# A second layer-norm output turned through memory and VectorE's 32x32 blocks instead of by TensorE

## The chip, the cores and the metric

The kernel runs on one core of a Trainium2 chip (8 cores, one program on one of them here). The metric is device time of one execution in microseconds. An engine name stands as in the profile: PE is TensorE, DVE is VectorE, ACT is ScalarE, POOL is GpSimd, SP is SyncE, which only issues the transfers.

## The reference

One transformer layer in fp32 on x of shape (8, 512, 256), with 16 heads of 16 channels. The feed-forward part is a router that picks 384 of the 512 tokens of each batch.

```
x = x + attention(layernorm(x))       # q, k, v = xn Wq^T, xn Wk^T, xn Wv^T
                                      # w = sigmoid(q k^T / 4); w = w / (sum(w) + 1e-6)
                                      # y = (w v) Wo^T
x = x + ffn(layernorm(x))             # xn2 = layernorm(x)
                                      # scores = xn2 . w_router; top 384 tokens of each batch
                                      # chosen tokens: gelu(xn2 w_block); others: xn2
```

## The kernel before

Tokens of a batch lie on the 128 partitions, in four chunks of 256 channels. All projections need the channels on the partitions, so each normed x has to be turned. Products are made of fp32r parts: an operand is split in a high part (a cast, by ACT) and a low part (a difference, by DVE), and a product is three passes (`PASSES`) by two channel chunks.

A step b works on several batches at once: attention of batch b, projections of batch b + 1, and the rest (output projection y, second norm, router, block product, gelu, output) of batch b - 1. Steps -1, 0, 1, then a loop over 2 to 5, then 6, 7 (the last, in halves of the queries) and 8 (the tail) are written by `run_steps`.

PE goes through a step in eight quads (`QUADS`). In each it runs the scores of two units, the weighted sum of the quad before, the scores of two more units, and then the jobs of `QUAD_JOBS` (lines 59 to 68) for this quad: q and k projections (`qk`), the output projection (`y`), turns of the first and second normed x (`nt`, `xt`), the turn of the router's scores (`sc`), the block product (`h`) and values (`v`). The third number of a job is the batch it works for, relative to b. Each job writes one of three PSUM banks (`MISC_BANKS`) and waits until the bank's last user has been read (`last_user`, line 326). Each engine's program is a fixed order written by hand, in a function `step` of its own; engines meet by semaphores alone.

From batch 2 on the first normed x isn't turned by PE: SP writes it to memory (`blocks_to_memory`), reads it back so that 32-token blocks lie with their channels in place (`blocks_from_memory`), DVE turns 32x32 blocks (`turn_blocks`, line 1118), ACT makes the high part (`hi_blocks`) and DVE the low part (`lo_blocks`). The second normed x (xn2, made by `norm_2`, line 1143) is turned by eight PE transposes (`transposes`, line 500, jobs `xt` in quad 4) into two PSUM banks, from which ACT (`hi_part`) and DVE (`lo_part`, line 1157) make xn2_t. Block product `h` is in quad 5, both halves one after the other, 24 matmuls.

Other functions that matter: `stats_2` (line 1135: residual, statistics, row statistics of both halves at once), `router` (1149), `count_higher` and `choose` (1255, 1271: how many scores are higher), `gelu_arg` and `gelu` (1279, 1284), `normalise` (1199: attention output of a group, which must empty the one bank of weighted sums), `take_values` (1225). On POOL: `inverse_root` (1629), `lo_attention` (1633), `residual_base` (1639, two operations in each of two calls), `output` (1650). On SP: `spill` and `stack` carry q and k through memory into their stacked layout, `load_x` brings x of batch b + 2.

Of the kernel before, what the change touches and what calls it, by code (L numbers as in the profile page):

```python
# [26 lines left out]
P = 128  # L27
# [43 lines left out]
EARLY_JOBS = [(quad, kind, i, m % MISC_BANKS, off) for m, (quad, kind, i, off) in enumerate(JOB_LIST)]  # L71
BANK = {(kind, i): bank for _, kind, i, bank, _ in EARLY_JOBS}
assert len(EARLY_JOBS) % MISC_BANKS == 0
# [3 lines left out]
JOBS = [job for job in EARLY_JOBS if job[1] != "nt"]  # L77
# [21 lines left out]
def jobs_of(step):  # L99
# [7 lines left out]
    if step == 0:  # L107
# [4 lines left out]
        ahead.insert([job[0] > 5 for job in ahead].index(True), (5, "qk", 2, third[3], 1))  # L112
# [5 lines left out]
    if step == LAST:  # L118
        return [(quad, k, i, LAST_XT if (k, i) == ("xt", 1) else bank, off) for quad, k, i, bank, off in JOBS if off == -1]
    if step == LAST - 1:  # L120

        return JOBS + [(QUADS - 1, k, i, bank, 1) for _, k, i, bank, _ in early]
# [21 lines left out]
def layer(nc, x, wq_t, wk_t, wv_t, wo_t, w_router, w_block, out):  # L144
    parts = nc.dram_tensor("qk_parts", (4 * PARTS + 2, P, S), F32, kind="Internal").ap()
    xn_d = nc.dram_tensor("xn_blocks", (P, TC, H), F32, kind="Internal").ap()
    x_d = x.rearrange("b (s p) h -> b p s h", p=P)
    out_d = out.rearrange("b (s p) h -> b p s h", p=P)

    with ExitStack() as ctx:  # L150
# [72 lines left out]
        x_loaded = sem("x_loaded")  # L223
        turned = sem("turned")
        blocks_out = sem("blocks_out")
        blocks_in = sem("blocks_in")
        blocks_turned = sem("blocks_turned")
        spilled = [sem(f"spilled{i}") for i in range(2)]
# [66 lines left out]

        READY_WEIGHTS = {"qk": 2, "v": 3, "y": 4, "h": 5}
# [44 lines left out]
        def run_steps(eng, step):  # L341

            def flags(b):
                return {off: has(b, off) for off in (-1, 0, 1, 2)}
# [9 lines left out]
        def _(sp):  # L354
# [5 lines left out]
            for i, (_, w_d) in enumerate(WEIGHTS):  # L360
                sp.dma_start(raw[i], w_d.rearrange("(c p) o -> p c o", p=P)).then_inc(weight_in[i], 16)
            sp.dma_start(wr[:, :], w_router.rearrange("(a h) -> a h", a=1).broadcast_to([P, H])).then_inc(wr_in, 16)
# [20 lines left out]
            def stack(value, half):  # L383

                sp.wait_ge(spilled[half], value["spilled", half])
                for g in (2 * half, 2 * half + 1):
# [19 lines left out]
            def blocks_to_memory(value):  # L406

                if value["turned"] is not None:
                    sp.wait_ge(blocks_turned, value["turned"])
# [12 lines left out]
            def values(b, on):  # L422
# [23 lines left out]
                if on[-1]:  # L446
                    value["out", 0], value["out", 1] = nth(b - 1, 2, 0), nth(b - 1, 2, 1)
# [1314 lines left out]
```

## Time and profile before

| | |
|---|---|
| median of 3 runs | 375.75 us (375.56 to 375.78) |
| profiled execution | 375.79 us, its span 374.0 us |
| granted PE clock, mean | 0.998 |
| PE busy | 361.2 us (97%) |
| PE weight loads busy | 205.2 us (55%) |
| ACT busy | 314.5 us (84%) |
| DVE busy | 285.2 us (76%) |
| POOL busy | 88.7 us (24%) |
| DMA queue of SP | 60.96 MB, 64.6% of 16 engines |

Busy time is the sum over the instructions of an engine, with register, branch and wait instructions left out. A share of the whole span mixes stages; a steady step and its own rows say more. The chain of waits follows back from the last instruction to what released each one: an engine on it without a break is the one that sets the time there.

### The profile page before, as it was taken

To read this page: it belongs to the slowest core of one execution; us is meant where nothing else is said; L and a number is where in the kernel's file an instruction comes from. 1 tells how busy PE (TensorE), PEld (TensorE's weight loads), DVE (VectorE), ACT (ScalarE), POOL (GpSimd) and SP (SyncE) were. 2 spreads that over 40 slices of the span, in tenths; PEclk is the share of its full clock that TensorE was granted. 3 is DMA by queue.
4 is the path that set the end of the run, shared out by engine and by line. 5 is a ranking of instruction groups with operands and counts; after the bars stand their busy time and mean duration, and the time that the engine had idled before them with its cause. 6 is when DMAs were issued, how large, how long until landed. Compare 5 with 4: busy or idle time off the path is not lost.

```text
span 374.0 us, 7919 instructions
## 1 busy us (share of the span) xinstructions
PE 361.2 (97%) x2680; PEld 205.2 (55%) x2680; DVE 285.2 (76%) x877; ACT 314.5 (84%) x393; POOL 88.7 (24%) x86
## 2 busy tenths in 40 slices
PE   7999999999999999999999999999999999999982
PEld 7754454545554465546555465446545566557672
DVE  5974345689957998579958898579967895579897
ACT  4578988989889998889888998889989997898871
POOL 4010011012711063111810054110820144010234
PEclk9999999999999999999999999999999999999999
DMA  6479385795958775695848786596948576830011
GB/s 213 166 199 176 115 202 131 223 204 156 202 193 183 188 168 174 202 191 172 212 147 206 169 192 192 175 181 184 194 155 221 129 176 176 215 56 4 1 58 56
DMA packets 44072, 61.27 MB, mean 164 GB/s; under 512 B 15952, under 2 KB 29136, under 8 KB 44048
## 3 DMA queue, kind: packets, MB, share of 16 engines
q1 hardware_dynamic: 44048, 60.96, 64.6%
q8 instruction: 14, 0.23, 0.3%
q14 instruction: 10, 0.08, 0.1%
HBM read 36.83 MB, written 24.12 MB: 163 GB/s over the span
## 4 chain that ended last, share of the span: by engine, by line
PE 85%; DVE 7%; ACT 3%; DMA 1%; issue 1%; SPq 0%; POOL 0%; DVEq 0%; ACTq 0%
PE ps_m L518 29%; PE ps_o L660 27%; PE ps_s L637 19%; PE ps_o L709 4%; PE ps_s L687 3%; ACT pr L884 2%; PE ps_m L503 2%; DMA pr<-in_L_attn_Wk 1%; PE ps_m L602 1%; DVE split L1184 1%; PE ps_m L612 1%; DVE qk_st L1195 1%; DVE higher L1397 1%; PE ps_m L722 0%; DVE xn L1378 0%
## 5 line engine op out<-in xcount | busy, mean ns | idle before, releaser
L884 ACT ACTIVATE pr<-ps_s 128x1024 f32<-128x1024 f32 x256 | 248.9, 1029 | 32.4 <-PE ps_s L637 27.4
L660 PE MATMUL ps_o<-pr,v_x 128*32 128x512 f32 x896 | 107.9, 598 | 0.2 <-DVE v_in L1237 0.2
L637 PE MATMUL ps_s<-qk_st 48*128 48x512 f32 x448 | 84.4, 451 | 0.8 <-ACT pr L884 0.6
L637 PEld LDWEIGHTS ps_s<-qk_st 48*128 48x128 f32 x448 | 36.7, 184 | 63.2 <-ACT pr L884 48.2
L660 PEld LDWEIGHTS ps_o<-pr,v_x 128*32 128x32 f32 x896 | 23.3, 109 | 49.4 <-issue 48.2
L1636 POOL TENSOR_TENSOR att_t<-att,att_t 128x512 fp32r<-128x512 f32 x13 | 16.7, 1288 | 128.1 <-ACT att_t L877 128.1
L1631 POOL TENSOR_TENSOR rstd<-ve,minus_half 128x4 f32<-128x4 f32 x14 | 14.2, 1014 | 120.0 <-DVE ve L1064 120.0
L1167 DVE TENSOR_TENSOR split<-ps_m,split 128x512 fp32r<-128x512 f32 x32 | 22.0, 687 | 17.4 <-ACT split L870 17.4
L1209 DVE STREAM_TRANSPOSE o_x<-ps_o 128x512 f32<-128x512 f32 x28 | 20.0, 714 | 10.7 <-PE ps_o L660 10.7
L518 PE MATMUL ps_m<-wv,xn_t 128*128 128x256 f32 x192 | 26.9, 289 | 0.0
L518 PEld LDWEIGHTS ps_m<-wv,xn_t 128*128 128x128 f32 x192 | 23.6, 188 | 5.7 <-issue 5.7
L518 PE MATMUL ps_m<-xn_t,wq 128*128 128x512 f32 x90 | 24.8, 410 | 0.0
L518 PE MATMUL ps_m<-xn_t,wk 128*128 128x512 f32 x90 | 24.2, 404 | 0.0
L518 PE MATMUL ps_m<-wo,att_t 128*128 128x256 f32 x168 | 23.7, 290 | 0.1
L870 ACT CAST split<-ps_m 128x512 fp32r<-128x512 f32 x32 | 19.1, 596 | 5.3 <-PE ps_m L518 4.5
L518 PEld LDWEIGHTS ps_m<-wo,att_t 128*128 128x128 f32 x168 | 20.9, 188 | 4.7 <-issue 4.6
L1125 DVE STREAM_TRANSPOSE xn_c<-xn_b 128x512 f32<-128x512 f32 x12 | 7.8, 690 | 16.9 <-DMA xn_b<-xn_blocks 16.9
L518 PEld LDWEIGHTS ps_m<-xn_t,wq 128*128 128x128 f32 x90 | 15.7, 188 | 7.5 <-issue 4.9
L1659 POOL TENSOR_TENSOR y_out<-base,h_out 128x512 f32<-128x512 f32 x14 | 18.0, 1291 | 4.8 <-DVE att_t L1351 4.8
L518 PE MATMUL ps_m<-wb,xn_t 128*128 128x256 f32 x144 | 18.8, 286 | 0.0
L518 PEld LDWEIGHTS ps_m<-xn_t,wk 128*128 128x128 f32 x90 | 16.2, 188 | 4.2 <-issue 1.0
L518 PEld LDWEIGHTS ps_m<-wb,xn_t 128*128 128x128 f32 x144 | 17.6, 188 | 1.6 <-issue 1.6
(142 smaller groups left out, 497.9 us busy)
## 6 DMA issues: line engine op xcount, KB each, us to landing
qk_st<-qk_parts SPq DMA_DIRECT2D x62, 256.0 KB, 4.7
qk_parts<-split SPq DMA_DIRECT2D x28, 512.0 KB, 3.4
qk_st<-qk_parts SPq DMA_DIRECT2D x62, 128.0 KB, 5.9
out<-y_out SPq DMA_DIRECT2D x15, 256.0 KB, 3.1
x_in<-in_L_attn_x SPq DMA_DIRECT2D x7, 512.0 KB, 8.8
x<-in_L_attn_x SPq DMA_DIRECT2D x7, 512.0 KB, 3.8
xn_blocks<-xn SPq DMA_DIRECT2D x6, 512.0 KB, 2.6
xn_b<-xn_blocks SPq DMA_DIRECT2D x24, 128.0 KB, 3.4
```

Source lines behind the costliest of these rows:

```text
L518: mm = nc.tensor.matmul(ps_out, left(l, c), right(r, c), start=c == 0 and n == 0, stop=c == HC - 1 and n == len(PASSES) - 1)
L637: mm = nc.tensor.matmul(ps_s[:, n % 2, tile * S:(tile + 1) * S], k_st[rows, pair, kc * P:(kc + 1) * P], q_st[rows, pair, :], start=True, s ...
L660: mm = nc.tensor.matmul(ps_o[j * VW:(j + 1) * VW, :], v_x[:, kc, GROUP * g + j, :], pr[:, p, kk, j, :], start=kc == 0, stop=kc == TC - 1)
L687: mm = nc.tensor.matmul(ps_s[:, n % 2, first:first + Q], k_st[rows, 2 * g + pair, kc * P:(kc + 1) * P], q_st[rows, 2 * g + pair, half * Q: ...
L709: mm = nc.tensor.matmul(ps_o[j * VW:(j + 1) * VW, 0:Q], v_x[:, kc, GROUP * g + j, :], weights[:, j % 2, j // 2, :], start=kc == 0, stop=kc ...
L870: nc.scalar.copy(split_part(i, 0), ps_m[bank_of("qk", i, b)][:, :]).then_inc(part1, 1)
L884: nc.scalar.activation(pr[:, r % 2, kk, 2 * pair:2 * pair + 2, :].rearrange("p j q -> p (j q)"), ps_s[:, n % 2, :], ACT.Sigmoid, scale=SCA ...
L1167: nc.vector.tensor_tensor(split_part(i, 1), ps_m[bank_of("qk", i, b)][:, :], split_part(i, 0).bitcast(F32), ALU.subtract).then_inc(taken[" ...
L1209: nc.vector.transpose(o_x[:, :, :].rearrange("p c w -> p (c w)"), ps_o[:, :]).then_inc(o_turned, 1)
L1631: nc.gpsimd.tensor_tensor(rstd[:, :], ve[:, :], minus_half[:, :], ALU.pow).then_inc(rstd_done, 1)
L1636: nc.gpsimd.tensor_tensor(att_t[:, 1, i, :], att[:, i, :], att_t[:, 0, i, :].bitcast(F32), ALU.subtract).then_inc(att_lo, 1)
L1659: nc.gpsimd.tensor_tensor(y_out[:, chunks, :], base[:, chunks, :], h_out[:, chunks, :], ALU.add).then_inc(out_ready, 1)
```

## The change

The second normed x of batches 0 to 5 takes the way through memory. xn2 of a batch is written and read back in two halves of its tokens (`rows_to_memory`, `rows_from_memory`), turned by DVE in the same buffers as the first x (`turn_rows`), split by ACT (`hi_rows`) and DVE (`lo_rows`, from xn_c and xn2_t, both in SBUF). `stats_2`, the root and `norm_2` go by halves. The jobs `xt` stay in the last step alone. `h` moves from quad 5 to 6, `v` 0 from 6 to 5; in the last step `h` stays in quad 5. The banks of v and h are now named (`OWN_BANK`). In step 6 the third and fourth qk job of batch 7 move from quad 7 to 5 and 6. The rows of the block weights are loaded in another order, to match the block layout; for the last two batches, which are turned by PE, eight transfers lay them out again in xn_b. SP stacks group 3 later, loads x of b + 2 later, and writes a batch's output one step later. On DVE the gelu's second half stands behind the norm and values of the following batches; on POOL the root of batch b + 2 is ahead of the outputs.

```diff
@@ QUAD_JOBS
+    (("v", 0, 1),),
     (("h", 0, -1), ("h", 1, -1)),
-    (("v", 0, 1),),
     (("v", 1, 1),),
...
+LAST_QUAD = {"h": 5}
+OWN_BANK = {("v", 0): 1, ("h", 0): 2, ("h", 1): 0, ("v", 1): 1}
-JOBS = [job for job in EARLY_JOBS if job[1] != "nt"]
+JOBS = [job for job in EARLY_JOBS if job[1] not in ("nt", "xt")]
...
-        return JOBS + [(QUADS - 1, k, i, bank, 1) for _, k, i, bank, _ in early]
+        second = [(5 + m, k, i, bank, 1) for m, (_, k, i, bank, _) in enumerate(early)]
+        return sorted(second + JOBS, key=lambda job: job[0])
@@ SP
+            def weights_in_halves():
+                sp.wait_ge(rows_turned, nth(LAST - 2, 2, 1))
+                sp.wait_ge(weight_lo, READY_WEIGHTS["h"])
+                for c in range(HC):
+                    for q in range(P // BLOCK):
+                        g = 2 * c + q // 2
+                        sp.dma_start(last_wb[q * BLOCK:(q + 1) * BLOCK, :, c, :].bitcast(F32),
+                                     wb[g * BLOCK:(g + 1) * BLOCK, :, q % 2, :].bitcast(F32)).then_inc(last_wb_in, 16)
+            def rows_to_memory(value, i):
+                own = slice(2 * i, 2 * i + 2)
+                sp.wait_ge(ln2_done, value["normed2", i])
+                sp.dma_start(xn2_d.rearrange("(t p) h -> p t h", p=P)[:, own], xn2[:, own, :]).then_inc(rows_out, 16)
+            def rows_from_memory(value, i):
+                sp.wait_ge(rows_out, value["rows_out", i])
+                if i == 0:
+                    sp.wait_ge(blocks_turned, value["turned"])
+                own = slice(i * BLOCKS // 2, (i + 1) * BLOCKS // 2)
+                by_row = xn2_d.rearrange("(s j) h -> j s h", j=BLOCK)
+                for g in range(P // BLOCK):
+                    width = HC * BLOCK
+                    sp.dma_start(xn_b[g * BLOCK:(g + 1) * BLOCK, own, :],
+                                 by_row[:, own, g * width:(g + 1) * width]).then_inc(rows_in, 16)
...
+                if on[-2] and not is_last(b):
+                    finished(b, value)
...
-                    stack(value, 1)
+                    stack(value, 1, range(1) if on[1] and on[-1] else range(2))
...
+                if on[1] and on[-1]:
+                    rows_to_memory(value, 0)
+                    rows_from_memory(value, 0)
+                    rows_to_memory(value, 1)
+                    stack(value, 1, range(1, 2))
+                    spill(value, 0)
+                    rows_from_memory(value, 1)
+                    spill(value, 1)
+                    if on[2]:
+                        sp.wait_ge(ln1_done, value["normed"])
+                        load_x(b + 2)
+                    stack(value, 0)
@@ PE, job h
-                    if i == 0:
-                        pe.wait_ge(taken["xt"], nth(m, 2, 1))
+                    pe.wait_ge(taken["xt"], nth(m, 2, i))
@@ ACT
+            def hi_rows(b, i):
+                act.wait_ge(rows_turned, nth(b, 2, i))
+                nc.scalar.copy(xn2_t[:, 0, :, i * Q:(i + 1) * Q].rearrange("p c (s j) -> p c s j", j=BLOCK),
+                               xn_c[:, i * BLOCKS // 2:(i + 1) * BLOCKS // 2, :, :].rearrange("p s c j -> p c s j")
+                               ).then_inc(hi["xt"], 1)
...
-                if r == 6 and on[-1] and not is_last(b):
+                if r == QUADS - 1 and on[-1] and not is_last(b):
                     gate(b - 1, 1)
...
-                        if not is_last(b) and r == 6 and on[-1]:
+                        if not is_last(b) and r == QUADS - 1 and on[-1]:
                             gate(b - 1, 0)
+                        if not is_last(b) and r in (5, 6) and on[-1]:
+                            hi_rows(b - 1, r - 5)
@@ DVE
+            def turn_rows(b, i):
+                dve.wait_ge(rows_in, b * 128 + 64 * (i + 1))
+                dve.wait_ge(hi["nt"], nth(b + 2, 2, 1))
+                own = slice(i * BLOCKS // 2, (i + 1) * BLOCKS // 2)
+                nc.vector.transpose(xn_c[:, own, :, :].rearrange("p s c j -> p (s c j)"),
+                                    xn_b[:, own, :].rearrange("p s w -> p (s w)")).then_inc(rows_turned, 1)
+            def lo_rows(b, i):
+                dve.wait_ge(hi["xt"], nth(b, 2, i))
+                own = slice(i * Q, (i + 1) * Q)
+                blocks = xn_c[:, i * BLOCKS // 2:(i + 1) * BLOCKS // 2, :, :].rearrange("p s c j -> p c s j")
+                nc.vector.tensor_tensor(xn2_t[:, 1, :, own].rearrange("p c (s j) -> p c s j", j=BLOCK), blocks,
+                                        xn2_t[:, 0, :, own].bitcast(F32).rearrange("p c (s j) -> p c s j", j=BLOCK),
+                                        ALU.subtract).then_inc(taken["xt"], 1)
@@ DVE, order of a step
                     lo_blocks(b + 1, 0)
+                if on[-1]:
+                    norm_2(b - 1, 0)
                 if turning:
                     lo_blocks(b + 1, 1)
...
-                    norm_2(b - 1)
+                    norm_2(b - 1, 1)
                     router(b - 1)
...
                     normalise(b, 1)
                 if on[-1]:
-                    lo_part("xt", b - 1, 0, xn2_t)
+                    turn_rows(b - 1, 0)
                 if on[1]:
                     split_rest(b + 1, 1)
...
                     count_higher(b - 1, range(TC))
                     choose(b - 1)
+                    lo_rows(b - 1, 0)
+                    turn_rows(b - 1, 1)
+                if isinstance(b, int) and b == LAST - 1:
+                    split_rest(b + 1, 2)
+                if on[1]:
+                    take_values(b + 1, 0)
...
+                if on[-1]:
+                    lo_rows(b - 1, 1)
+                if on[-1]:
+                    normalise(b, 2)
...
                     gelu_arg(b - 1, 0)
                     gelu_arg(b - 1, 1)
+                if on[2] and not first:
+                    stats_1(b + 2)
                 if on[-1]:
                     gelu(b - 1, 0)
+                if on[2] and not first:
+                    norm_1(b + 2)
                 if on[1]:
+                    take_values(b + 1, 1)
+                if on[-1]:
                     gelu(b - 1, 1)
```

## Rows read from the trace of the kernel before

**Rows 1.** Windows: busy us and instructions of each engine, clock, DMA share, GB/s.
```profile
183.80:226.40 42.60, 42.60 (x302) 22.93 (x302) 34.69 (x105) 38.23 (x47) 11.82 (x11) 1.00 0.74 185
```

**Rows 2.** Chain of waits, one middle step: start us, us, what (instructions).
```profile
186.06 0.68 PE ps_s L637 x4
...
210.45 0.44 PE ps_m L503 x4
...
212.28 0.53 PE ps_m L503 x4
212.80 0.66 PE ps_s L637 x4
...
215.99 3.07 PE ps_m L518 x24
...
222.23 1.61 PE ps_m L518 x12
223.84 0.69 PE ps_s L637 x4
...
228.66 0.68 PE ps_s L637 x4
```

**Rows 3.** Timeline of DVE, that step: start, us, line, [idle before <-releaser].
```profile
188.76 0.72 DVE L1209 STREAM_TRANSPOSE o_x<-ps_o 128x512 f32<-128x512 f32 x1 [0.39 <-PE ps_o L660]
...
196.58 1.30 DVE L1125 STREAM_TRANSPOSE xn_c<-xn_b 128x512 f32<-128x512 f32 x2 [2.66 <-DMA xn_b<-xn_blocks]
...
204.63 0.17 DVE L1055 TENSOR_TENSOR mv<-stats 128x4 f32<-128x4 f32 x1
...
206.62 1.38 DVE L1070 TENSOR_SCALAR xn<-x,mean,rstd 128x256 f32<-128x256 f32 x4 [1.12 <-POOL rstd L1631]
...
210.03 0.70 DVE L1209 STREAM_TRANSPOSE o_x<-ps_o 128x512 f32<-128x512 f32 x1
...
211.27 0.43 DVE L1215 TENSOR_TENSOR att_x<-o_x,rden 128x256 f32<-128x256 f32 x1
...
212.62 0.69 DVE L1161 TENSOR_TENSOR xn_t<-ps_m,xn_t 128x512 fp32r<-128x512 f32 x1 [0.18 <-ACT xn_t L851]
...
214.42 0.73 DVE L1263 TENSOR_SCALAR_CACHE_REDUCE higher<-s_row,score 128x512 bf16<-128x512 f32 x1
...
217.23 0.35 DVE L1265 SCALAR_TENSOR_TENSOR higher<-s_row,score,before 128x128 bf16<-128x128 f32 x1
...
218.30 1.45 DVE L1265 SCALAR_TENSOR_TENSOR higher<-s_row,score,before 128x128 bf16<-128x128 f32 x1
...
220.15 1.28 DVE L1281 SCALAR_TENSOR_TENSOR gate_in<-gate_in,ps_m 128x512 f32<-128x512 f32 x2
...
223.08 0.93 DVE L1215 TENSOR_TENSOR att_x<-o_x,rden 128x256 f32<-128x256 f32 x1
```

**Rows 4.** Timeline of ACT, that step.
```profile
201.87 0.62 ACT L858 CAST xn_t<-xn_c 128x512 fp32r<-128x512 f32 x1
...
217.62 0.62 ACT L877 CAST att_t<-att 128x512 fp32r<-128x512 f32 x1
```

**Rows 5.** Timeline of POOL, that step.
```profile
218.32 1.29 POOL L1636 TENSOR_TENSOR att_t<-att,att_t 128x512 fp32r<-128x512 f32 x1 [11.73 <-ACT att_t L877]
220.32 1.04 POOL L1643 TENSOR_TENSOR base<-xn,passed 128x512 f32<-128x512 f32 x1 [0.71 <-DVE passed L1277]
221.44 1.29 POOL L1647 TENSOR_TENSOR base<-base,x 128x512 f32<-128x512 f32 x1
222.68 1.04 POOL L1643 TENSOR_TENSOR base<-xn,passed 128x512 f32<-128x512 f32 x1
```

**Rows 6.** DMA issues of the page: count, KB each, us to landing.
```profile
xn_blocks<-xn SPq DMA_DIRECT2D x6, 512.0 KB, 2.6
```

**Rows 7.** Timeline of SP, that step: its DMA issues.
```profile
191.11 2.64 SPq L419 DMA_DIRECT2D xn_b<-xn_blocks  x4
...
199.05 3.60 SPq L401 DMA_DIRECT2D qk_st<-qk_parts  x8
```

More of the change, by code:

```diff
@@ L111, in jobs_of @@
         third = next(job for job in early if job[2] == 2)
-        ahead.insert([job[0] > 5 for job in ahead].index(True), (5, "qk", 2, third[3], 1))
+        ahead.insert([job[0] > 6 for job in ahead].index(True), (6, "qk", 2, third[3], 1))
         return [*early, *values, *ahead]
@@ L223, in layer @@
         x_loaded = sem("x_loaded")
+        x1_in = sem("x1_in")
         turned = sem("turned")
@@ L343, in flags @@
             def flags(b):
-                return {off: has(b, off) for off in (-1, 0, 1, 2)}
+                return {off: has(b, off) for off in (-2, -1, 0, 1, 2)}
             for b in (-1, 0, 1):
@@ L381, in spill_first, with stack @@
                                  ).then_inc(spilled[i // 2], 16)
-            def stack(value, half):
+            def stack(value, half, groups=range(2)):
                 sp.wait_ge(spilled[half], value["spilled", half])
-                for g in (2 * half, 2 * half + 1):
+                for g in (2 * half + i for i in groups):
                     if g == 0 and value["scored", g] is None:
@@ L406, in blocks_to_memory @@
             def blocks_to_memory(value):
-                if value["turned"] is not None:
-                    sp.wait_ge(blocks_turned, value["turned"])
+                if value["rows_turned"] is not None:
+                    sp.wait_ge(rows_turned, value["rows_turned"])
                 sp.wait_ge(ln1_done, value["normed"])
@@ L445, in values @@
                     value["based"] = nth(b - 1, 2, 1)
-                if on[-1]:
-                    value["out", 0], value["out", 1] = nth(b - 1, 2, 0), nth(b - 1, 2, 1)
+                if on[-1] and on[1]:
+                    for i in range(2):
+                        value["normed2", i] = nth(b - 1, 2, i)
+                        value["rows_out", i] = (b - 1) * 32 + 16 * (i + 1)
+                if on[-2]:
+                    value["out", 0], value["out", 1] = nth(b - 2, 2, 0), nth(b - 2, 2, 1)
                 if not isinstance(b, int):
@@ L450, in values, with finished @@
                 return value
+            def finished(b, value):
+                for i in range(2):
+                    sp.wait_ge(out_ready, value["out", i])
+                    sp.dma_start(out_d[b - 2, :, 2 * i:2 * i + 2], y_out[:, 2 * i:2 * i + 2, :]).then_inc(turned, 16)
             def step(b, on):
@@ new lines, in stats_2 @@
+                dve.wait_ge(stats2_done, nth(b, 8, 4 * i))
+                mv = mv2[:, own, :]
+                m0, s0, m1, s1 = (stats2[:, own, k] for k in (1, 2, 4, 5))
+                nc.vector.tensor_tensor(mv[:, :, 0], m0, m1, ALU.add)
+                nc.vector.tensor_tensor(mv[:, :, 1], m0, m1, ALU.subtract)
+                nc.vector.tensor_tensor(mv[:, :, 2], s0, s1, ALU.add).then_inc(stats2_done, 1)
+                dve.wait_ge(stats2_done, nth(b, 8, 4 * i + 1))
+                nc.vector.tensor_scalar(mean2[:, own], mv[:, :, 0], 0.5, None, ALU.mult)
@@ new lines, in stats_2, with norm_2 @@
+                nc.vector.tensor_scalar(mv[:, :, 3], mv[:, :, 2], 1.0 / H, EPS_LN, ALU.mult, ALU.add)
+                nc.vector.scalar_tensor_tensor(mv[:, :, 4], mv[:, :, 1], 0.25, mv[:, :, 1],
+                                               ALU.mult, ALU.mult).then_inc(stats2_done, 1)
+                dve.wait_ge(stats2_done, nth(b, 8, 4 * i + 2))
+                nc.vector.tensor_tensor(ve2[:, own], mv[:, :, 3], mv[:, :, 4], ALU.add).then_inc(stats2_done, 1)
+            def norm_2(b, i):
+                dve.wait_ge(rstd2_done, nth(b, 2, i))
+                for t in (2 * i, 2 * i + 1):
+                    op = nc.vector.tensor_scalar(xn2[:, t, :], x1[:, t, :], mean2[:, t:t + 1], rstd2[:, t:t + 1],
+                                                 ALU.subtract, ALU.mult)
+                op.then_inc(ln2_done, 1)
@@ L1652, in output @@
                 pool.wait_ge(base_done, nth(b, 2, i))
-                pool.wait_ge(turned, 48 * b + 16)
+                if not (isinstance(b, int) and b == 0):
+                    pool.wait_ge(turned, 32 * b)
                 if isinstance(b, int) and b == LAST - 1:
```

120 lines of the change are left out of this document (62 added, 58 removed).

## The prediction

> **What bounds the kernel now.** I read the busy times of a step in the middle first. PE is busy 42.60 of 42.60 us, ScalarE 38.23, VectorE 34.69, the DMA engines 0.74, at a granted clock of 1.00, the 2.4 GHz level [rows 1]. Then the chain of waits: it stays on PE through all of quads 0 to 7, one step is 228.66 - 186.06 = 42.60 us, and its pieces join without a gap [rows 2]. So a PE instruction taken away is worth its full time, as long as nothing makes PE wait. The reader should next see how near the others are. VectorE's timeline has idle time only in small pieces (0.39, 2.66, 1.12, 0.18 us) [rows 3], and what it does in quads 4 to 6 is one unbroken row. That is where the change puts its new chain, so I worked the step out in order of time. All clock times below are those of this step.
>
> **What is removed.** Eight transposes, 0.44 + 0.53 = 0.97 us of PE per step [rows 2], in the six steps of batches 0 to 5: 5.8 us. ScalarE's and VectorE's two copies per step keep their number and size (a copy out of the block layout took 0.62 us [rows 4], as nt's two do now), so they cost nothing new where they stand in time.
>
> **PE's new due times.** Quad 4 ends at 212.80 - 0.97 = 211.83. Quad 5 now holds v0: scores, weighted sum, scores, 3.19 (215.99 - 212.80), and v0 1.61, to 216.62. In quad 6 h0 is due at 216.62 + 3.19 = 219.81 and h1 at 221.35; without waits quad 7 would start at 222.87, where it is at 223.84 now [rows 2].
>
> **VectorE up to the block product.** Added are a second set of seven small operations (204.63 to 206.62 - 1.12 = 205.50: 0.87 us [rows 3]) and two block turns (1.30 for the two of xn_b, 0.65 each). Taken away from behind the second root is half of the normalisation (1.42 to 0.72 us), since its first half now fills the wait for ScalarE between the two lo_blocks. The x normalisation of the next batch also goes ahead of the second value copy, so xn is written about 0.6 us earlier and the 2.66 us wait for its blocks [rows 3] ends earlier by as much, which pays for most of the 0.87. Between nothing gained and 0.6 gained, I take 0.5: the first scores are counted with that lead. In the old order normalise 1 ran from 210.03, and lo_xt0, split, lo_xt1 stood between 212.62 and 214.42; now it is turn_rows(0) and split. Counting starts at 214.42 - 0.65 - 0.6 = 213.2, at the latest 213.8. It took 214.42 to 220.15 with choose, of which 1.1 was one operation of 1.45 instead of 0.35 us [rows 3].
>
> **The port.** That operation started at 218.30, when GpSimd's lo_attention started at 218.32 and ran 1.29 us [rows 3, 5]; the same happened to att_x at 223.08, 0.93 instead of 0.43 us, beside GpSimd's base at 222.68 for 1.04. Both have two SBUF inputs. The old gelu_arg (220.15, 1.28 for two, one input from PSUM) ran beside GpSimd's base untouched. So an operation with two SBUF inputs waits for the end of the GpSimd operation that runs, and the other way round. The old lo_xt copies read PSUM. The new lo_rows read xn_c and xn2_t, both in SBUF, and stand right where GpSimd has its longest row of work (base, from 220.32 on: 1.04, 1.29, 1.04 and again [rows 5]).
>
> The Trainium skill ("SBUF — State Buffer", section "SBUF: two separate sides") has this as an exclusive lock held for a whole instruction, whoever comes first. It speaks against this change: by it the sum is the forecast, without it (a shared, slower pass) it would be rival A. The two rows just named agree with it.
>
> **lo_rows(0), h0.** ScalarE's att copy is at 217.62 now [rows 4]; with quads 0.97 earlier but hi_rows(0) ahead of it, about 216.75, so lo_attention runs 217.4 to 218.7. Counting and choose end at 217.8, or at 219.3 if its last two-input operation is caught. Either way lo_rows(0) ends between 219.4 and 220.0. h0 waits 0 to 0.25 us; I take 0.1.
>
> **turn_rows(1), lo_rows(1), h1.** GpSimd's first base operation can start only as lo_rows(0) lets go, 219.4, to 220.45, and the second runs 220.5 to 221.8. Meanwhile turn_rows(1) 0.65, hi_rows(1) on ScalarE 0.62, two hand-overs of 0.06: lo_rows(1) is ready at 220.75, some 0.2 us behind the start of the second base. It waits to 221.8 and ends at 222.5, and h1, due at 221.35, waits 1.15 us. Bounds: 0 if it slips in first, 1.7 if lo_rows(0) ended at 220.0. I take 1.15, since both starts hang on the same event and keep their distance. The wait of ScalarE in hi_rows(1) (from 219.2) costs nothing: the sigmoids behind it are wanted only in quad 7.
>
> **End of the step.** gelu(1) now stands last, behind stats_1, norm_1 and the second values. norm_1 waits for GpSimd's root (1.12 [rows 3]); then 1.4 + 0.7 + 0.8 us of VectorE end about 3.3 us into the next step, and qk2, whose PSUM bank h1 had, is due 3.2 into it. It also pushes normalise 3, now at 188.76 behind PE, by some 0.5 us, which ScalarE's split in quad 0 hides. Wait: 0 to 0.3, taken as 0.2.
>
> **Transfers.** Added per step: 0.5 MB out and 0.5 MB back in 256 byte pieces. The same for xn now takes 2.6 us from issue to landing [rows 6] and, from the first of four issues at 191.11 to the turn, 5.5 us [rows 7]. SyncE writes rows 0 at about 203.2, reads them from 206.2, landed 211.1, wanted at 211.9. Half 1: written 208.9, then stack of group 3 (eight issues took 3.60 [rows 7], four 1.8), spill 0, and read from 211.3; behind 1.25 MB of queue it lands near 218.5, wanted at 219.4 or later. load_x waits until then, lands near 221, wanted at 225.5; stack 0 starts some 3 us later than before and lands about 2 us ahead of its first scores. All hidden, with 0.8 us of room at the narrowest, and a DMA share of 0.74 that goes to about 0.83. Price of a late landing: its own time, in five steps.
>
> **Sum.** Per step of batches 0 to 4: -0.97 + 0.1 + 1.15 + 0.2 = +0.48, by 5: +2.4. Step of batch 5: qk2 and qk3 of the last batch stand ahead of h0 and give 3 us, so neither lo_rows is waited for; qk3 waits 0.05 for take_values(0): -0.9. Last step: one more set of small operations and a second root, 0 to 0.3, and eight weight transfers on an idle queue: +0.1. Together +1.6 on the profiled execution's 375.79 (span 374.0 and 1.8 around it), 0.04 over the median: 377.4.
>
> **Rivals.**
> A. lo_rows(1) is not caught: it ends at 221.4 and h1 is on time. -0.97 + 0.1 + 0.2 = -0.67 by 5, -0.9: -4.2, so 371.6. For it: only 0.2 us decide, and a count that ends earlier moves both. Against: the equal 1.1 us catch in each of the six steps shows how fixed such meetings are.
> B. Everything is hidden, the end of the step too: -5.8 + 0.1, so 370.1. Against: VectorE's unbroken row.
> C. Slower by transfers: rows 1 land after 219.4. If the queue serves half 1 behind stack 3 and spill 0 some 2 us later than worked out, turn_rows(1), in order on VectorE with the values and normalise 2 behind it, holds h1 by 1.2 us more: +6, so 383. It decides from a landing at 219.4 on.
> D. The catch is smaller (0.6): -0.07 by 5, -0.9: 374.9, no clear change.
>
> **Chances.** Forecast 0.45, A 0.2, B 0.08, C 0.1, D 0.17. The forecast's own range is 376 to 380.5 (h1's wait 0.9 to 1.7). Range 371.3 to 381. About 0.2% (0.75 us) is what a measurement of this kernel tells from no change. Faster by over that (below 375.0): A, B, half of D and a little of the forecast, 0.39; slower (over 376.5): 0.44; between 0.17.
>
> **What would show it.** PE's transposes of xn2 left in the last two steps alone; h0 due near 219.8 of the step; a gap ahead of h1 of some 1.2 us whose releaser is VectorE's lo_rows; lo_rows(1) of 1.3 to 1.8 us where 0.69 is normal; GpSimd's base around it. No gap and a step of 41.9 us show A. VectorE's turn of rows 1 released by a DMA shows C. The prediction is wrong if lo_rows(1) takes 0.69 us, or if the step is under 42.4.

## The result, and the profile after

The changed kernel takes 383.27 us (median of 4 runs, 382.99 to 383.54), the kernel before 375.74 beside it: a ratio of 1.0201, 95% interval 1.0184 to 1.0219. The forecast was 377.4. So the sign was right and the size was not: 7.5 us were lost and not 1.6, and the time lies above the range.

Views are read in the order of the prediction. First the page (busy time of the engines, then the engines' shares of the chain that ended last) of the changed kernel:

```profile
PE 358.1 (94%) x2632; PEld 200.1 (52%) x2632; DVE 309.4 (81%) x938; ACT 314.3 (82%) x393; POOL 96.1 (25%) x93
...
issue 35%; PE 28%; DVE 18%; POOL 12%; DMA 3%; ACT 2%; SPq 1%; DVEq 0%; POOLq 0%
```

PE has 3.1 us less work than before and is on 28% of the chain, where it was on 85%. The chain now goes over DVE and POOL. The same is in the busy times of one middle step (width, then PE, PE weight loads, DVE, ACT, POOL, clock, DMA share, GB/s), which answers to [rows 1]:

```profile
191.20:235.40 44.20, 42.20 (x296) 22.12 (x292) 39.08 (x114) 38.14 (x48) 12.97 (x12) 1.00 0.78 202
```

The step is 44.20 us and not 42.60. DVE has 4.4 us more in it, where the added operations are 0.87 + 1.30 = 2.17 us; the rest is waiting inside instructions. The DMA share rose from 0.74 to 0.78, the clock stayed at 1.00.

PE's waits in the changed kernel (engine, what it worked on, released by; us in total, times, longest):

```profile
PE ps_m L587 <- DVE h_out L1399: 5.6, 5, 1.1
...
PE ps_m L587 <- DVE xn_t L1228: 4.3, 5, 1.0
```

Both come in five steps. The second is the one that was forecast, h1 behind lo_rows(1). The first was to be 0.2 us a step and is 1.1. PE's timeline of that step (start, us, [idle before <-releaser]) shows both, and a third loss that has no idle time of its own:

```profile
197.02 0.73 PE L707 MATMUL ps_s<-qk_st 48*128 48x512 f32 x4
...
199.54 1.08 PE L707 MATMUL ps_s<-qk_st 48*128 48x512 f32 x4
...
224.96 1.70 PE L587 MATMUL ps_m<-wb,xn_t 128*128 128x256 f32 x12
227.48 1.67 PE L587 MATMUL ps_m<-wb,xn_t 128*128 128x256 f32 x12 [0.83 <-DVE xn_t L1228]
229.09 0.73 PE L707 MATMUL ps_s<-qk_st 48*128 48x512 f32 x4
...
238.25 1.67 PE L587 MATMUL ps_m<-xn_t,wq 128*128 128x512 f32 x6 [1.09 <-DVE h_out L1399]
```

The scores at 199.54 take 1.08 us where a set of four takes 0.73: they wait within the group for ScalarE. A wait at the first matmul of a group is shown as idle, one inside the group as a longer group. So the waits are best read from start to start, between jobs that every version has. PE's step, cut at the first qk product (quad 0), at the one of quad 2, at h0 and at the scores behind h1, in us (the same step of each kernel; in the kernel before h0 is in quad 5, so its two middle pieces have another content):

| kernel | quad 0 to 2 | to h0 | h0, h1 | to quad 0 | step |
|---|---|---|---|---|---|
| before | 15.79 | 10.94 | 3.06 | 12.81 | 42.60 |
| after | 16.13 | 14.80 | 4.13 | 9.16 | 44.22 |
| e1 outputs late | 16.88 | 14.80 | 4.12 | 8.20 | 44.00 |
| e2 base late | 16.13 | 14.81 | 3.31 | 9.45 | 43.70 |
| e3 both late | 16.87 | 14.80 | 3.31 | 8.51 | 43.49 |
| e8 outputs a step later | 15.80 | 14.79 | 3.30 | 8.50 | 42.39 |
| e11 with the rest of the order | 15.79 | 14.81 | 3.06 | 8.00 | 41.66 |
| e12 gelu ahead of the norm | 16.69 | 15.62 | 4.12 | 8.00 | 44.43 |

e11's row is the step without any wait: 0.94 under the step before, which is the eight transposes. Against it the changed kernel loses 0.34 + 1.07 + 1.16 = 2.57, less 0.01 at h0, in each step.

VectorE's timeline of the same step of the changed kernel answers to [rows 3]:

```profile
190.19 2.34 DVE L1193 TENSOR_SCALAR xn<-x_in,mean,rstd 128x256 f32<-128x256 f32 x4 [0.34 <-POOL rstd L1750]
...
193.12 0.86 DVE L1399 SCALAR_TENSOR_TENSOR h_out<-h_sig,routed,ps_m 128x256 f32<-128x256 f32 x2
193.90 0.70 DVE L1319 STREAM_TRANSPOSE o_x<-ps_o 128x512 f32<-128x512 f32 x1
194.64 0.83 DVE L1321 TENSOR_SCALAR den<-o_x 128x16 f32<-128x16 f32 x1
...
222.68 0.17 DVE L1384 TENSOR_REDUCE rank<-count 128x4 f32<-128x16 f32 x1
222.89 0.97 DVE L1386 TENSOR_SCALAR routed<-rank 128x4 f32<-128x4 f32 x1
...
223.84 0.68 DVE L1228 TENSOR_TENSOR xn_t<-xn_c,xn_t 128x512 fp32r<-128x512 f32 x1
...
225.83 1.51 DVE L1228 TENSOR_TENSOR xn_t<-xn_c,xn_t 128x512 fp32r<-128x512 f32 x1
227.26 0.70 DVE L1319 STREAM_TRANSPOSE o_x<-ps_o 128x512 f32<-128x512 f32 x1
...
228.59 1.28 DVE L1325 TENSOR_TENSOR att_x<-o_x,rden 128x256 f32<-128x256 f32 x1
...
234.41 2.34 DVE L1193 TENSOR_SCALAR xn<-x_in,mean,rstd 128x256 f32<-128x256 f32 x4 [0.34 <-POOL rstd L1750]
...
237.34 0.86 DVE L1399 SCALAR_TENSOR_TENSOR h_out<-h_sig,routed,ps_m 128x256 f32<-128x256 f32 x2
```

And GpSimd's, answering to [rows 5]:

```profile
190.13 1.29 POOL L1784 TENSOR_TENSOR y_out<-base,h_out 128x512 f32<-128x512 f32 x1
194.15 1.29 POOL L1784 TENSOR_TENSOR y_out<-base,h_out 128x512 f32<-128x512 f32 x1 [2.73 <-DVE h_out L1399]
...
222.54 1.29 POOL L1760 TENSOR_TENSOR att_t<-att,att_t 128x512 fp32r<-128x512 f32 x1 [11.10 <-ACT att_t L955]
...
225.50 1.29 POOL L1771 TENSOR_TENSOR base<-base,x 128x512 f32<-128x512 f32 x1
226.74 1.50 POOL L1767 TENSOR_TENSOR base<-xn,passed 128x512 f32<-128x512 f32 x1
228.31 1.28 POOL L1771 TENSOR_TENSOR base<-base,x 128x512 f32<-128x512 f32 x1
...
234.35 1.28 POOL L1784 TENSOR_TENSOR y_out<-base,h_out 128x512 f32<-128x512 f32 x1
```

Lay one over the other. lo_rows(1) starts at 225.83 and is held until the base operation ends at 225.50 + 1.29 = 226.79; then it needs its 0.55 more. The norm (L1193) starts at 234.41, when the output of 234.35 has just started, and ends at 236.75: 2.34 us, where the same four instructions took 1.39 in the kernel before (186.98 to 188.37 in its timeline). gelu(1), three places behind it, ends at 238.20, and the qk product that needs its bank starts at 238.25. The small den at 194.64 waits for the output of 194.15, and the 128x4 operation at 222.89 ends with lo_attention at 223.83. Beside GpSimd operations in the same places the reduce (0.17) and the block turn (0.70) take their usual time. So does gate_in, which ran beside the base in the kernel before (two in 1.28 us, [rows 3, 5]) and runs free here (1.27).

### The profile page after: what moved, and what is told of

It reads as the page before. It is cut to its first block, busy times and chain, and to the rows that moved or that the text cites. A ratio compares the mean times of both kernels' runs of the same rounds, so it can differ in the third digit from the quotient of the medians.

```text
span 381.3 us, 8030 instructions
## 1 busy us (share of the span) xinstructions
PE 358.1 (94%) x2632; PEld 200.1 (52%) x2632; DVE 309.4 (81%) x938; ACT 314.3 (82%) x393; POOL 96.1 (25%) x93
## 4 chain that ended last, share of the span: by engine, by line
issue 35%; PE 28%; DVE 18%; POOL 12%; DMA 3%; ACT 2%; SPq 1%; DVEq 0%; POOLq 0%
PE ps_m L587 8%; PE ps_o L730 7%; PE ps_s L707 4%; PE ps_o L779 4%; POOL base L1767 3%; PE ps_s L757 3%; POOL att_t L1760 3%; POOL base L1771 3%; DVE stats L1127 2%; POOL rstd L1755 2%; DVE xn L1193 2%; POOL rstd L1750 2%; ACT pr L962 1%; DVE h_out L1399 1%; DMA xn_blocks<-xn 1%
## 5 line engine op out<-in xcount | busy, mean ns | idle before, releaser
L707 PE MATMUL ps_s<-qk_st 48*128 48x512 f32 x448 | 85.4, 453 | 1.3 <-ACT pr L962 0.6
L1755 POOL TENSOR_TENSOR rstd<-ve,minus_half 128x2 f32<-128x2 f32 x14 | 9.8, 702 | 79.8 <-DVE ve L1250 79.8
L587 PE MATMUL ps_m<-wb,xn_t 128*128 128x256 f32 x144 | 19.9, 288 | 4.3 <-DVE xn_t L1228 4.3
L1325 DVE TENSOR_TENSOR att_x<-o_x,rden 128x256 f32<-128x256 f32 x28 | 17.1, 611 | 1.0
```

The source lines that it names most:

```text
L587: mm = nc.tensor.matmul(ps_out, left(l, c), right(r, c), start=c == 0 and n == 0, stop=c == HC - 1 and n == len(PASSES) - 1)
L707: mm = nc.tensor.matmul(ps_s[:, n % 2, tile * S:(tile + 1) * S], k_st[rows, pair, kc * P:(kc + 1) * P], q_st[rows, pair, :], start=True, s ...
L1325: nc.vector.tensor_tensor(att_x[:, :, g % 2, :], o_x[:, :, 0:D], rden[:, g, :].unsqueeze(2).broadcast_to([P, BLOCKS, D]), ALU.mult).then_i ...
L1755: nc.gpsimd.tensor_tensor(rstd2[:, own], ve2[:, own], minus_half[:, own], ALU.pow).then_inc(rstd2_done, 1)
```

## The experiments

The theory at the start: the changed kernel's time is lost where GpSimd holds VectorE, at three places: the base at lo_rows(1), the output at the norm, the output at den. Rivals: the transfers set the time, or VectorE's row as a whole is too long, so that a wait removed here comes back there.

**e1, outputs late.** GpSimd's first output of a batch waits for both halves of the gelu, so it doesn't run beside the norm.

```
-                    pool.wait_ge(taken["h"], nth(b, 2, i))
+                    pool.wait_ge(taken["h"], nth(b, 2, 1))
```

> Both outputs of a batch on GpSimd wait for the second half of its gelu, so none runs beside norm_1. Port theory: norm_1 takes 1.4 us instead of 2.34, gelu(1) ends 0.95 us earlier, qk2 waits about 0.15 us instead of 1.10 in each of five steps: a step of 43.3 us instead of 44.22, 379 us. If VectorE's row is simply too long for the step (rival), the wait turns up at another place and the time stays within 1 us of 383.3. If the transfers hold the step, no change either.

382.28 us, ratio 1.0163 (1.0147 to 1.0180). VectorE and GpSimd at the start of the step (e1):

```profile
190.68 1.38 DVE L1193 TENSOR_SCALAR xn<-x_in,mean,rstd 128x256 f32<-128x256 f32 x4 [0.34 <-POOL rstd L1750]
...
194.16 0.81 DVE L1321 TENSOR_SCALAR den<-o_x 128x16 f32<-128x16 f32 x1
...
195.30 1.18 DVE L1325 TENSOR_TENSOR att_x<-o_x,rden 128x256 f32<-128x256 f32 x1
...
193.64 2.56 POOL L1784 TENSOR_TENSOR y_out<-base,h_out 128x512 f32<-128x512 f32 x2 [3.01 <-DVE h_out L1399]
```

The norm takes 1.38 again and the end of the step falls from 9.16 to 8.20, as the theory has it. But both outputs now stand beside den and att_x: 1.4 us of catches there, and the piece from quad 0 to 2 grows by 0.75. The catch moved and most of the gain with it. The expected 379 us missed, and the time is where the rival had it (within 1 us of 383.3). But the rows show how it came: the new loss is made by the same two GpSimd operations, standing beside two other operations of VectorE.

**e2, base late.** GpSimd's base waits until lo_rows(1) is done.

```
             def residual_base(b, i):
 
                 pool.wait_ge(rank_done, nth(b, 4, 3))
+                pool.wait_ge(taken["xt"], nth(b, 2, 1))
```

> GpSimd's base work waits until both lo_rows are done. Port theory: lo_rows(1) takes 0.69 us instead of 1.51, h1 no longer waits 0.83, a step 0.8 us shorter, 379.2 us; qk2 still waits 1.1. Rival (VectorE's order is too long anyway): what h1 gains, qk2 waits more, 383 us.

381.03 us, ratio 1.0137 (1.0120 to 1.0154). VectorE and GpSimd (e2):

```profile
224.85 0.69 DVE L1228 TENSOR_TENSOR xn_t<-xn_c,xn_t 128x512 fp32r<-128x512 f32 x1
...
225.69 1.04 POOL L1768 TENSOR_TENSOR base<-xn,passed 128x512 f32<-128x512 f32 x1 [2.83 <-DVE xn_t L1228]
```

lo_rows(1) is 0.69 us, and h0 with h1 goes from 4.13 to 3.31. So 0.82 of the 1.07 us ahead of h1 is the catch; 0.24 is the chain of turn, high part and low part itself. A third of the gain goes at once to the end of the step (9.16 to 9.45), since den (0.56) and att_x (1.28) are still caught behind lo_rows(1). The expected 379.2 us missed by 1.8; the rival's 383 missed by 2.

**e3, both.** The two edits together.

> Both edits together. Port theory: the two gains add, a step of about 42.5 us, 375 to 376 us, which is the time before the change. Rival of a full VectorE: under half of the sum, over 379.5 us.

379.85 us, ratio 1.0111 (1.0085 to 1.0137). The step is 43.49. Each edit alone gave 0.22 and 0.52 us a step, both 0.73: they add up. What is left of the loss is 1.08 at the start of the step, 0.51 at its end and 0.25 at h1. The 375 to 376 us that were expected missed, and by the number alone this is again the rival's side (over 379.5). These three runs show the single catches; that GpSimd's work is the cause of the whole loss needs e4 and e11.

**e4, nearly no base and output.** GpSimd's base and output leave out all but 4 columns of 256; everything else stays. The two base operations are cut in the same way as the output below.

```
-                nc.gpsimd.tensor_tensor(y_out[:, chunks, :], base[:, chunks, :], h_out[:, chunks, :],
+                nc.gpsimd.tensor_tensor(y_out[:, chunks, 0:4], base[:, chunks, 0:4], h_out[:, chunks, 0:4],
```

> Leaves out GpSimd's base and output work but for 4 of 256 columns, so GpSimd hardly holds the port. Port theory: all catches go (norm_1 0.95, lo_rows 0.83, att_x 0.85, den 0.67), PE waits nowhere in a step, 41.7 to 41.9 us each, 371 us. If VectorE's own row is too long even so, a step stays over 42.6 us and the time over 375.

375.26 us, ratio 0.9986 (0.9958 to 1.0014). PE waits for VectorE at the two places no more, but for 0.25 us at h1 in the last two steps. One of the waits that are left is new (e4):

```profile
PE ps_s L707 <- DMA qk_st<-qk_parts: 4.2, 6, 1.4
```

8 of the 11.7 us between the changed kernel and e6 below come back here, so GpSimd's work beside VectorE is the first layer of the loss. Behind it the transfers show as a second: the steps are 43.86, 43.30, 42.60 and 41.90 us, the first three longer mostly by what the stacks of q and k come late. The expected 371 us, which had no such layer, missed. With the faster VectorE the batch's x, row and output transfers meet them in the queue.

**e5, fewer turns, in the kernel before.** PE turns one of the four chunks of the second normed x per half: 6 of 8 transposes less, 0.73 us of PE.

```
-                    mm = transposes(bank, xn2, i)
+                    mm = transposes(bank, xn2, i, range(TC) if is_last(b) else range(1))
```

> The kernel before, with PE turning one of four chunks of xn2 in the steps ahead of the last one (leaves the other three out); nothing else moved. If a us of PE is worth a us when nothing else changes, 6 of 8 transposes go, 0.73 us in each of six steps, 4.4 us: 371.4. If ScalarE, VectorE or the transfers stand right behind PE already before the change, less: 374 or more.

376.97 us, ratio 1.0033 (1.0019 to 1.0048), so no gain (the expectation of another engine right behind PE, 374 or more), and the step is still 42.60. PE in quad 4 (e5), to be laid beside [rows 2]:

```profile
212.56 0.33 PE L503 MATMUL ps_m<-ident,xn 128*128 128x128 f32 x1 [0.20 <-ACT s_row L863]
212.82 0.73 PE L637 MATMUL ps_s<-qk_st 48*128 48x512 f32 x4
213.49 1.92 PE L660 MATMUL ps_o<-pr,v_x 128*32 128x512 f32 x16
215.34 1.04 PE L637 MATMUL ps_s<-qk_st 48*128 48x512 f32 x4
216.31 3.14 PE L518 MATMUL ps_m<-wb,xn_t 128*128 128x256 f32 x24
```

The part of PE that went away turned into waits for ScalarE, 0.20 us in the open at 212.56 and 0.31 within the scores at 215.34 (1.04 against 0.73); some 0.2 of the 0.73 stands in neither. And h0 starts as late behind quad 2's qk product as it did: 10.91 and 10.94 us. ScalarE's row there has no gap from 211.92 to 218.83: four copies (s_row, two of xn_t, one split), four sigmoids, att_t, gate_in. "PE is busy 42.60 of 42.60" in [rows 1] was true and still didn't mean that each PE instruction is worth its time; a second engine stood right behind it in quad 4. In the changed kernel the copies of quad 4 are spread over quads 4 to 6, and the 0.94 came in full once nothing else was late (e11). So the term -0.97 was right in its size, though the reason given for it was not enough.

**e6, no base and no row transfers.** As e4, and without the transfers of the second normed x.

> Leaves out GpSimd's base and output work as e4_no_base does, and also the way of xn2 through memory (stale blocks are turned; VectorE's and ScalarE's work stays). If the transfers are the layer that holds e4_no_base at a step of 42.6 us, the scores of quad 4 wait no more for their stack: a step of 41.8 us, 371 us. If VectorE's own length is that layer, it stays at 375.

371.58 us, ratio 0.9878 (0.9861 to 0.9894); the step is 41.88, with 0.24 left at h1, and the 371 us expected came in. The two layers together are the whole loss but for this 0.24.

**e7, e4 with the output transfers behind the stack of group 2.**

> e4_no_base with one more edit: the two transfers of a finished batch's output stand behind the stack of group 2, not ahead of the spills. If what is late is the place in SyncE's queue and not the bytes, the stack lands 1.0 to 1.4 us earlier and the wait of 0.7 in quad 4 goes: 371.5 to 373 us. If the bytes as a whole hold it, 375.

374.77 us (372.07 to 376.98), ratio 0.9954 (0.9914 to 0.9993). The expected 371.5 to 373 missed, and 375 (the bytes as a whole) is nearer. But its interval overlaps that of e4, so this alone settles nothing on the order of the transfers.

**e8, outputs a step later.** The whole computation. The base is late as in e2; the two outputs of a batch go behind lo_attention(b - 1, 1) of the next step; their transfers go behind the stack of group 2.

```
             def residual_base(b, i):
+                pool.wait_ge(taken["xt"], nth(b, 2, 1))
...
                 if on[-2]:
+                    output(b - 2, 0)
+                    output(b - 2, 1)
...
-                    output(b - 1, 0)
-                    output(b - 1, 1)
```

> A whole kernel: the kernel after, with GpSimd's base behind both lo_rows, its outputs one step later beside VectorE's turn of the next x (which needs no second SBUF port), and the output's transfer behind the stack of group 2. If port and queue places are all of it, qk2, h1 and the stack wait for nothing, a step of 41.9 us, 371.5 to 373 us, faster than both. If VectorE's row is too long, 376 to 379.

377.47 us (374.17 to 377.75), ratio 1.0018 (0.9980 to 1.0056). The 371.5 to 373 that were expected missed; by its number this is the rival of a long VectorE row (376 to 379), which e11 answers. The profiled execution took 375.23, so its steps (42.39 to 42.41) don't show what the median lost beyond it. The piece from quad 0 to 2 is back at 15.80. Normalise 3 starts 0.14 us ahead of the qk product, as in the changed kernel (0.13), but with no output beside den (0.18) ScalarE's work in quad 0 is in time. That puts the 0.34 us at the scores of quad 1 down to the catch of den. The end of the step has 0.50 left.

**e10, low parts first.** e8, with the values of the second half ahead of the norm on VectorE, and GpSimd's lo_attention(b, 0) waiting until the ranks are done, so that the 128x4 operation isn't held.

```
+                if on[1]:
+                    take_values(b + 1, 1)
                 if on[2] and not first:
                     norm_1(b + 2)
-                if on[1]:
-                    take_values(b + 1, 1)
...
+                if on[-1]:
+                    pool.wait_ge(rank_done, nth(b - 1, 4, 3))
```

> e8_deferred with two more edits: values 1 are taken before norm_1 (in its wait for the root), and GpSimd's lo_attention of batch b waits until VectorE's choose is done, so it no longer catches choose (0.97 us where 0.17 is normal). Port theory: VectorE's row from the count to gelu(1) ends 1.1 us earlier, qk2's wait of 0.44 goes, a step of 41.9 to 42.0 us where the stack lands in time, 372.5 to 374 us. If the transfers hold it, the wait for the stack of group 3 grows by what qk2 gains: 375 or more.

374.95 us (373.52 to 376.72), ratio 0.9972 (0.9961 to 0.9984), above the 372.5 to 374 that were expected and next to the 375 named for transfers that hold it. Three of its four full steps take 41.65 us, with no wait. The first took 47.42 in the profiled execution. PE in that step, and the windows of the 16 matmuls, with the granted clock as the third number from the end (e10):

```profile
145.41 0.73 PE L707 MATMUL ps_s<-qk_st 48*128 48x512 f32 x4 [1.63 <-DMA qk_st<-qk_parts]
146.07 3.45 PE L730 MATMUL ps_o<-pr,v_x 128*32 128x512 f32 x16
```

```profile
146.07:149.52 3.45, 3.45 (x20) 0.67 (x18) 0.57 (x2) 1.91 (x2) 0.00 (x0) 0.54 0.88 268
```

Of the 5.8 us that it is longer, 2.9 are waits for stacks (0.52, 0.73 and the 1.63 above), and 0.90 is a wait for VectorE at quad 2, behind 3.24 us in which VectorE waited for the blocks of xn. Some 1.7 are not a wait at all: right behind the 1.63 us of idle the granted clock was 0.54, near its lower level (1.2 GHz), and the 16 matmuls that take 1.92 us elsewhere took 3.45. The granted clock of the whole step was 0.96, where the other three have 1.00.

**e11, output transfers last.** e10, and the transfer of a finished batch goes on SyncE's queue to just before the stack of the values.

```
-                if on[-2] and not is_last(b):
+                if on[-2] and isinstance(b, int) and b == B:
                     finished(b, value)
...
                         load_x(b + 2)
+                    if on[-2]:
+                        finished(b, value)
                     stack(value, 0)
```

> e10_lo_late with the transfer of the output put further back in SyncE's queue, into its wait ahead of stack 0, so that the rows and the stack of group 3 are served 1.3 us earlier. If the stack of group 3 is what holds some steps, 0.5 to 1 us less than e10_lo_late, 372 us, and less spread between executions. If it only pushes stack 0 and the next x late, the same or up to 1 us more.

371.92 us (371.33 to 373.63), ratio 0.9905 (0.9888 to 0.9922): faster than both kernels, with the whole computation, and as expected. The step, and what VectorE and GpSimd do in it (e11):

```profile
187.56:229.22 41.66, 41.66 (x294) 22.06 (x292) 36.99 (x114) 38.13 (x47) 12.74 (x11) 1.00 0.81 214
```

```profile
192.02 1.50 DVE L1357 COPY v_x<-v_in 128x512 f32<-128x512 f32 x1
...
216.23 0.17 DVE L1388 TENSOR_SCALAR routed<-rank 128x4 f32<-128x4 f32 x1
...
218.37 0.69 DVE L1230 TENSOR_TENSOR xn_t<-xn_c,xn_t 128x512 fp32r<-128x512 f32 x1
...
220.60 1.29 DVE L1327 TENSOR_TENSOR att_x<-o_x,rden 128x256 f32<-128x256 f32 x1
...
226.94 1.38 DVE L1195 TENSOR_SCALAR xn<-x_in,mean,rstd 128x256 f32<-128x256 f32 x4
...
191.95 2.72 POOL L1786 TENSOR_TENSOR y_out<-base,h_out 128x512 f32<-128x512 f32 x2
```

GpSimd does as much as in the changed kernel (12.74 us) and still holds VectorE in two places, the copy at 192.02 and att_x at 220.60. Both cost nothing: behind the copy VectorE waits for the blocks of xn anyway, and nobody is behind att_x in time. VectorE's busy time is 2.1 us under that of the changed kernel with the same operations. The DMA share is 0.81 against 0.78 in the changed kernel, and PE waits for nobody in this step. With as many operations on VectorE and more bytes moved per us, this leaves neither rival of the start for a middle step.

**e12, gelu ahead of the norm.** The changed kernel; on VectorE take_values(1) and gelu(1) stand ahead of the norm. GpSimd is untouched.

```
-                if on[2] and not first:
-                    norm_1(b + 2)
                 if on[1]:
                     take_values(b + 1, 1)
                 if on[-1]:
                     gelu(b - 1, 1)
+                if on[2] and not first:
+                    norm_1(b + 2)
```

> The changed kernel with one thing moved at the end of a step on VectorE: the second half's values and the gelu of block 1 come ahead of the layer norm (norm_1) of the next normed x. GpSimd's work and its order are those of the changed kernel. Theory (VectorE's row at the end of the step is late because norm_1 is held for 2.34 us behind GpSimd's output, and gelu(1) stands behind it): gelu(1) then ends 2 us or more earlier, the qk2 product's wait of 1.1 us a step falls under 0.3, and the price is that xn_b reaches memory 1.5 to 2 us later, so that the wait of the block turns for their reads (1.5 us after the output) grows by as much, part of it seen at the scores of quad 0; net 378 to 381.5 us. Rival (VectorE's row as a whole is the bound, so that its order changes nothing): the wait only changes its place, 382.5 to 384 us. Second rival (the transfers are the near second bound): the stacks of groups 2 and 3 come late by what xn_b is late, 383 to 387 us.

385.26 us, ratio 1.0251 (1.0234 to 1.0268). VectorE and one of PE's waits (e12):

```profile
236.20 0.86 DVE L1399 SCALAR_TENSOR_TENSOR h_out<-h_sig,routed,ps_m 128x256 f32<-128x256 f32 x2
236.98 2.34 DVE L1193 TENSOR_SCALAR xn<-x_in,mean,rstd 128x256 f32<-128x256 f32 x4
...
247.44 1.30 DVE L1205 STREAM_TRANSPOSE xn_c<-xn_b 128x512 f32<-128x512 f32 x2 [3.38 <-DMA xn_b<-xn_blocks]
```

```profile
PE ps_s L707 <- DMA qk_st<-qk_parts: 4.7, 6, 1.1
```

The wait at the end of the step is gone (8.00), so gelu(1)'s place behind the norm is what made it. The norm is now caught by the second output, again 2.34 us, and ends 2.2 us later against PE's qk product of quad 0; VectorE waits 3.38 us for the blocks where it was 1.31 to 1.56, and the piece from quad 0 to h0 grows by 1.4. The second rival named the outcome: here the transfers, started late, cost more than the wait that went.

**e13, SyncE's edit alone.** The changed kernel with e11's move of the output transfers, and nothing else.

> The changed kernel with the output transfers alone moved on SyncE's queue, from right behind the reads of xn_b to just ahead of the first stack of the values. Nothing on VectorE or GpSimd is touched. Theory (the waits of TensorE in the changed kernel come from VectorE behind GpSimd, the transfers are hidden as they stand): no difference that can be told, 382.8 to 383.8 us, with the h1 wait at 4.3 and the qk2 wait at 5.5 us in all. Rival (the row transfers crowd out the stacks, and TensorE's late scores come from there): 379 to 382 us, the scores' waits shorter, the other two unchanged.

383.13 us (382.95 to 384.03), ratio 1.0194 (1.0177 to 1.0211): no difference, as expected. As long as VectorE is late, the place of the output transfers is hidden. That e11 is 0.7% faster than e10 by moving the same transfers shows them as a layer that is seen only when the first is gone.

## Why the prediction was wrong

By its own steps, a middle step of the changed kernel brought to the clock of the step before (less 5.18 us, of which 4.84 up to quad 0 and 0.34 at the scores of quad 1):

- **The transposes, -0.97.** Measured -0.94 between two steps without waits (before, e11). Right, though e5 shows that the busy share was no proof of it.
- **h0, +0.1.** Forecast due 219.81, measured 219.78; lo_rows(0) ends at 219.34 (forecast 219.4 to 220.0), the wait is 0 and not 0.1. Right but for that.
- **h1, +1.15.** Second base operation forecast at 220.5, measured 220.32; lo_rows(1) ready 220.75, measured 220.65; let go 221.8, measured 221.61. From start to start h1 is 1.07 us late. Right in mechanism, place and size, with some luck on the way. The count was forecast to end the choice at 217.8, or at 219.3 if its last operation was caught. It wasn't caught, but routed, with one input, was held for 0.80 by lo_attention, so the choice ended at 218.75.
- **End of the step, +0.2.** This is the step that failed. Forecast: "norm_1 waits for GpSimd's root", then "1.4 + 0.7 + 0.8 us of VectorE". The order was right, and the wait for the root (0.34) was no trouble. But the norm took 2.34 and not 1.4 us, as GpSimd's output stands right behind the root in its new order and starts at the very moment. That is 0.96 us, and 0.2 + 0.96 is the 1.16 that was measured; e1, where the norm is free, has 0.20 left there. The prediction named the rule for operations with two SBUF inputs alone and looked no further at operations with one. The trace of the kernel before had such a case in its middle steps. Its den, with one input, took 0.28 us where it takes 0.18 free, and ended at 222.76, when GpSimd's base of 221.44 ended (222.73, [rows 5]):

```profile
222.48 0.28 DVE L1211 TENSOR_SCALAR den<-o_x 128x16 f32<-128x16 f32 x1
```

- **"Which ScalarE's split in quad 0 hides".** This failed for the same reason: normalise 3 started 0.3 us later against the qk product of quad 0 than before, which ScalarE could have hidden, but den was held for another 0.66, and the scores of quad 1 came 0.34 us late.
- **Transfers, nothing.** Right for the changed kernel: neither PE nor the turn of rows waits for a transfer in its middle steps, and e13 changes nothing. The share is 0.78 where about 0.83 was forecast; rows 0 were written at 202.6 (forecast 203.2). The room was smaller than it looked: e4 and e12 are at its end.
- **The remaining steps, -0.9 + 0.1.** From the last full step's qk product to the end the kernel before needs 375.79 - 274.40 = 101.39 us, the changed one 383.11 - 282.47 = 100.64: -0.75, where -0.8 was forecast. Right.

The sum with the measured terms: -0.94 - 0.01 + 1.07 + 1.16 + 0.34 = +1.62 a step, by 5 is 8.1, less 0.75 is 7.35; the two profiled executions differ by 383.11 - 375.79 = 7.32. The forecast had 0.48 a step: 1.14 short, of which 0.96 at the norm and 0.34 at den, less 0.16 from the three other terms.

In the sum of rival D, -0.35 - 0.9 + 0.1 gives 374.6 and not 374.9, which changes no chance. Rival C named 383 and a slower kernel, but by another mechanism: rows that come late. No turn of rows waits for a DMA here, so it isn't what happened. The chances for the sum's upper side were too small since it had one catch priced, and each new GpSimd place (output behind the root, output beside normalise 3, lo_attention beside the ranks) was a candidate for one more.

The Trainium skill ("SBUF — State Buffer", section "SBUF: two separate sides") gives the shared pair to whichever starts first for a whole instruction, and counts on VectorE's side operations with two SBUF inputs and also operations in a two-port performance mode. The forecast drew on the part about two inputs. The traces agree with that part (att_x 0.43 free and 1.28 us held). They fit the part about the mode as far as they reach: the fp32 copy and the scalar operations from SBUF to SBUF were held (below), but which mode they ran in, no run here shows.

## What to carry to other kernels

When GpSimd and VectorE both work, list for every GpSimd operation which VectorE operation stands beside it in the new order, for those with one SBUF input as well, and price each pair at what is left of the GpSimd operation, up to 1.3 us here. GpSimd's long operations cost nothing where VectorE waits for something else; another order alone, of three operations of GpSimd, of two neighbours on VectorE and of the output transfer, took 11.35 us off the changed kernel (e11), with no operation less. Before taking an engine's busy share as proof that it sets the time, look at what stands second in the same quad, and test an order by its effect on the transfers it starts too (e12).

## What the runs showed of the hardware

Not expected: some VectorE operations with a single fp32 tensor in SBUF as input and the output there also wait for a running GpSimd operation, to its end. They are the copy and the operations with scalars (TENSOR_SCALAR in the profile). Measured, free and held: four 128x256 norms 1.38 and 2.34 us; den 128x16 0.17 and 0.83; routed 128x4 0.17 and 0.97; the 128x512 copy v_x<-v_in 0.42 (before) and 1.50 (e11). So the loss follows what is left of the GpSimd operation and not the size of the one that waits. Den, routed, lo_rows and the copy each lost 0.14 us less than was left at their start (0.80, 0.94, 0.96 and 1.22), the four norms 0.26 less than 1.22. The smallest lose most against their own time. With two SBUF inputs: att_x 0.43 and 1.28, lo_rows 0.69 and 1.51. Not held beside a running GpSimd operation: the block turn 0.70, the reduce 0.17, and gate_in with an input from PSUM 0.64 each. The reciprocal (0.25 at 222.79 in the kernel before) and the four statistics of a norm (1.39 at 223.00 in e11) aren't held either, though they too read one tensor in SBUF. Why these are free was not tested. It works the other way round as well: GpSimd's first base operation, 1.04 us when free, took 1.42 beside lo_rows(0) in the changed kernel.

Open: why the first full step of e10 and e11 (47.42 and 42.73 us) is longer than the later ones; e4's fall from 43.86 to 41.90 over four steps in the same way. Waits for the stacks are most of it in e4 and half of it in e10, where the lower clock comes on top. In e11 PE waits for no stack in that step; its one long wait (0.90) is for VectorE, which had waited 3.19 us for the blocks of xn. No run took the transfers of that step apart.
